# Mixer: two products of one pair issued one behind the other

## The chip, the cores and the metric

One core of a Trainium2 chip runs the whole kernel. The metric is device time in microseconds (us). Three runs of the kernel before took 2600.12 us in the median (2599.62 to 2602.09). One more execution was profiled; it took 2594.54 us, and its span, from the first to the last instruction, is 2592.7 us.

## The reference, cut to what matters

The program is two layers on 1024 tokens (4 batches of 256) of 512 features: a selective scan, a mixture of low-rank experts, a Mamba-2 mixer, and a quantised feed-forward network. The change is in the mixer, in the part that computes this, chunk by chunk:

```
proj = h @ in_proj_w.T                          # gate, hid, B, C and dt
hBC  = silu(causal_conv(proj[hid, B, C]))
hc   = hid * dt                                 # per head of 64 columns
M    = (C B^T) * exp(segsum(A dt))              # one 256x256 causal kernel per head
y    = M @ hc + Dp * hid
yg   = y * silu(gate);  normalised over groups of 1024 columns
out  = yg @ out_proj_w.T                        # 8192 -> 512
```

There are 128 heads of 64 columns in 8 groups of 16 heads. The kernel always takes two heads together, a pair: 8 pairs in a group, 64 in all.

## The kernel before, in words

All of the mixer's groups are one block, `mixer_groups` (L1355). Every engine has its own instruction list, written out by hand, in steps `s` from 0 to 72, nine to a group (`PS` = 9, `g = s // 9`, and r stands below for `s % 9`). In step r = 0 TensorE projects B and C of the group (`is_bc`), in r = 1 to 8 one pair: `hid` into hT and `gate` into sg. A step's projection is four blocks `proj(s, j, ...)` of 12 matmuls (L78 to L80, three float32r products for each of 4 k tiles), into a ring of 3 PSUM banks, mg_pb. j = 0 and 1 are the two halves of the tokens for the first 128 columns, 2 and 3 for the second.

Beside the projection of step s, the pair `p` that was projected in step s - 1 is worked off (`turned_pair`). There is such a pair in 64 of the steps; such a step is called a slot here. It does, in this order:

- `turn(p, h)`, L1598: four transposes of hT to mg_tb, for half h of the tokens. VectorE's `times_step` (L1731) makes mg_hc from them.
- ScalarE's `decay` (L1929, L1935) writes an exponential for each of 8 units u (batch b = u // 2, head u % 2) to mg_gb, and VectorE's `kernel_of` (L1740) multiplies it into the kernel mg_m, four buffers for the 8 units. `clamp` (L1756, L1758) and `clamped` (L1916, L1917) make its argument mg_nd.
- `y_mm(p, b)`, L1615 and L1619: the products of batch b, four matmuls of float32 with 64 columns each (eight in the records) from mg_m and mg_hc to mg_py. It waits for `kernel_of` of units 2b and 2b + 1. The kernels of units 4 and 5 wait for `y_mm(p, 0)`, those of 6 and 7 for `y_mm(p, 1)`, as these read the buffers that they overwrite.
- VectorE's `skip(p, h)` (L1765) reads mg_py behind the two products of half h; then GpSimd's `gated` (L1529) and `squares` (L1544, L1546) run.

The pairs of the group before are projected back by output tiles: `out_tile(g, m)`, 24 matmuls into mg_tb, eight tiles in a group, two in each of the steps r = 1 to 4 from the second group on. A tile needs VectorE's `low` (L1781), which needs ScalarE's `high` (L1944), which waits for the tile before. VectorE's `add` (L1789) takes the tile from mg_tb. So of the 64 slots 21 have two tiles (r = 2, 3, 4 in seven groups; r = 1 has no pair to work off), and 43 have none.

In r = 5 to 8 the next group's output weights are prepared (`high_weight` L1951 on ScalarE, `low_weight` L1794 on VectorE). Conv taps are L1885 (ScalarE, first tap) and L1713 (VectorE, three taps), silu is L1895, the gate L1902; GpSimd's `split` (L1517, L1519) makes high and low parts of the next weights, in the order shown in the listing. The order of VectorE in a slot with tiles is: times_step 0, kernels 0 and 1, times_step 1, low of tile 0, clamp 1, tap, kernels 2 and 3, three taps, kernels 4 and 5, clamp 3, two taps, add of tile 0, low of tile 1, skip 0, kernels 6 and 7, add of tile 1, skip 1.

Of the kernel before, what the change touches and what calls it, by code (L numbers as in the profile page):

```python
# [75 lines left out]
def mm3(pe, out, lhs, rhs, start, stop):  # L76

    pe.matmul(out, lhs[0], rhs[0], start=start, stop=False)  # L78
    pe.matmul(out, lhs[0], rhs[1], start=False, stop=False)  # L79
    return pe.matmul(out, lhs[1], rhs[0], start=False, stop=stop)  # L80
# [1274 lines left out]
def mixer_groups(nc, sem, sb, banks, I, xT, acc, cst, eps, acs_dram, tab_dram, yb, wogh, wogl, rs):  # L1355
# [11 lines left out]
    def is_bc(s):  # L1367
        return s % PS == 0

    def pair_of(s):  # L1370
        return s // PS * PAIRS + s % PS - 1
# [4 lines left out]
    def conv_n(s, j):  # L1376
        return s // PS * CONVS + (j if is_bc(s) else 4 + 2 * (s % PS - 1) + j)

    def turned_pair(s):

        return pair_of(s - 1) if s and not is_bc(s - 1) else None

    def out_tiles(s):

        g, r = divmod(s, PS)
        return [(g - 1, 2 * (r - 1)), (g - 1, 2 * (r - 1) + 1)] if g and s < NSTEP and 1 <= r <= 4 else []
# [17 lines left out]
    with ExitStack() as c:  # L1404
# [55 lines left out]
        with nc.Block() as block:  # L1460
# [104 lines left out]
            def _(pe):  # L1565
                n_out, n_hc = [0], [0]

                def proj(s, j, part):
                    if s >= NSTEP:
                        return  # L1570
                    if part == 0:
                        if j == 0:
                            pe.wait_ge(s_lo, s + 1)
                        t = 4 * s + j - len(pb)
                        if t >= 0:
                            s1, j1 = divmod(t, 4)
                            if is_bc(s1) or j1 < 2:
                                pe.wait_ge(s_cv, conv_n(s1, j1) + 1)
                            else:
                                pe.wait_ge(s_gt, 2 * pair_of(s1) + j1 - 1)  # L1580
                    n0, t0 = P * (j // 2), HALF * (j % 2)
                    out = pb[(4 * s + j) % len(pb)]
                    for k in (2 * part, 2 * part + 1):
                        i = mm3(pe, out[:], (wh[s % 2][:, k, n0:n0 + P], wl[s % 2][:, k, n0:n0 + P]),
                                (xT[0][:, k, t0:t0 + HALF], xT[1][:, k, t0:t0 + HALF]), k == 0, k == KD - 1)
                    if part:
                        i.then_inc(s_proj, 1)

                def turn(p, h):
                    s = step_of(p)  # L1590
                    pe.wait_ge(s_silu, conv_n(s, h) + 1)
                    if n_hc[0]:
                        pe.wait_ge(s_hc, n_hc[0])
                    if n_out[0]:
                        pe.wait_ge(s_acc, n_out[0])
                    for m in range(4):
                        mt = 4 * h + m
                        i = pe.transpose(tb[:, m * P:(m + 1) * P], hT[s % 2][:, mt * P:(mt + 1) * P], ident)  # L1598
                    i.then_inc(s_t, 1)
                    n_hc[0] = 2 * p + h + 1  # L1600

                def y_mm(p, b):
                    g, q = divmod(p, PAIRS)
                    h, o = b // 2, (b % 2) * SEQ
                    pe.wait_ge(s_m, p * U + 2 * b + 2)
                    pe.wait_ge(s_hc, 2 * p + h + 1)
                    if b % 2 == 0:
                        if p:
                            pe.wait_ge(s_y1, 2 * (p - 1) + h + 1)
                        if q == 0:  # L1610
                            pe.wait_ge(s_cbe, BATCH * (g + 1))
                    for hh in range(2):
                        r = slice(hh * HP, (hh + 1) * HP)
                        kern = mm[(2 * b + hh) % 4]
                        pe.matmul(py[h][r, o:o + SEQ], hc[:, 2 * b, r], kern[:, P:BLK], start=True, stop=False)  # L1615
                    for hh in range(2):
                        r = slice(hh * HP, (hh + 1) * HP)
                        kern = mm[(2 * b + hh) % 4]
                        pe.matmul(py[h][r, o + P:o + SEQ], hc[:, 2 * b + 1, r], kern[:, 0:P],  # L1619
                                  start=False, stop=True).then_inc(s_y, 1)  # L1620

                def shared_kernels(g):
                    s = g * PS
                    pe.wait_ge(s_silu, conv_n(s, 3) + 1)
                    if g:
                        pe.wait_ge(s_m, g * PAIRS * U)
                        pe.wait_ge(s_y1, 2 * g * PAIRS)
                    B, C = hT[s % 2], sg[s % 2]
                    for b in range(BATCH):
                        t = b * SEQ  # L1630
                        if g and cb_bank[b] is gb[1]:
                            pe.wait_ge(s_sd, g)
                        pe.matmul(cb_bank[b][:, P:BLK], B[:, t:t + P], C[:, t:t + SEQ], start=True, stop=True)
                        pe.matmul(cb_bank[b][:, 0:P], B[:, t + P:t + SEQ], C[:, t + P:t + SEQ],
                                  start=True, stop=True).then_inc(s_cb, 1)

                def square_sums(g):
                    pe.wait_ge(s_sq, 2 * (g + 1) * PAIRS)
                    pe.wait_ge(s_m, (g + 1) * PAIRS * U)
                    for n in range(MT):  # L1640
                        i = pe.matmul(gb[1][:, BLK + n:BLK + n + 1], ssq[:, n * P:(n + 1) * P],
                                      cst[:, C_ONE:C_ONE + 1], start=True, stop=True)
                    i.then_inc(s_ss, 1)

                def out_tile(g, m):
                    n = g * MT + m
                    pe.wait_ge(s_yl, n + 1)
                    if m == 0:
                        pe.wait_ge(s_wgl, (g + 1) * PAIRS)
                    if n:  # L1650
                        pe.wait_ge(s_acc, n)
                    pe.wait_ge(s_hc, n_hc[0])
                    for k in range(PAIRS):
                        last = mm3(pe, tb[:], (yh[:, k, :], yl[:, k, :]), (wogh[:, k, :], wogl[:, k, :]),
                                   k == 0, k == PAIRS - 1)
                    last.then_inc(s_out, 1)
                    n_out[0] = n + 1

                for s in range(NSTEP + 1):
                    p, outs = turned_pair(s), out_tiles(s)  # L1660
                    if p is not None:
                        turn(p, 0)
                        proj(s, 0, 0)
                        proj(s, 0, 1)
                        turn(p, 1)
                        proj(s, 1, 0)
                        proj(s, 1, 1)
                        y_mm(p, 0)
                        if outs:
                            out_tile(*outs[0])  # L1670
                        proj(s, 2, 0)
                        proj(s, 2, 1)
                        y_mm(p, 1)
                        proj(s, 3, 0)
                        proj(s, 3, 1)
                        if outs:
                            out_tile(*outs[1])
                        y_mm(p, 2)
                        y_mm(p, 3)
                        continue  # L1680
                    proj(s, 0, 0)
                    proj(s, 0, 1)
                    proj(s, 1, 0)
                    proj(s, 1, 1)
                    if outs:
                        out_tile(*outs[0])
                        square_sums(s // PS - 1)
                    proj(s, 2, 0)
                    proj(s, 2, 1)
                    if not is_bc(s):  # L1690
                        shared_kernels(s // PS)
                    proj(s, 3, 0)
                    if outs:
                        out_tile(*outs[1])
                    proj(s, 3, 1)
# [848 lines left out]
```

## Time and profile before

| | |
|---|---|
| median of 3 runs | 2600.12 us |
| the profiled execution | 2594.54 us, span 2592.7 us |
| TensorE busy | 2379.1 us, 92% |
| VectorE busy | 1842.3 us, 71% |
| ScalarE busy | 1503.6 us, 58% |
| GpSimd busy | 1208.3 us, 47% |
| mean granted TensorE clock | 0.964 |

The mixer's groups run from about 790 to 2240 us of the span. In the stretch from 1190 to 1390 us, 200 us long, TensorE was busy for 198.68 us at a granted clock of 1.00, VectorE for 140.19 us, ScalarE for 144.23 us and GpSimd for 97.20 us. A row of the timeline gives the start in us from the span's start, the duration, the engine, the line, the operation with its output and inputs, how many instructions are merged in it, and in brackets the idle time before it and what ended that. Matmuls overlap in the records, so the time that a block takes is read from the start of its first to the start of the next block's first.

### The profile page before, as it was taken

To read this page: it belongs to the slowest core of one execution; us is meant where nothing else is said; L and a number is where in the kernel's file an instruction comes from. 1 tells how busy PE (TensorE), PEld (TensorE's weight loads), DVE (VectorE), ACT (ScalarE), POOL (GpSimd) and SP (SyncE) were. 2 spreads that over 40 slices of the span, in tenths; PEclk is the share of its full clock that TensorE was granted. 3 is DMA by queue.
4 is the path that set the end of the run, shared out by engine and by line. 5 is a ranking of instruction groups with operands and counts; after the bars stand their busy time and mean duration, and the time that the engine had idled before them with its cause. 6 is when DMAs were issued, how large, how long until landed. Compare 5 with 4: busy or idle time off the path is not lost. (4 is left out here: it accounts for less than half of the span.)

```text
span 2592.7 us, 38284 instructions
## 1 busy us (share of the span) xinstructions
PE 2379.1 (92%) x13836; PEld 1920.2 (74%) x13836; DVE 1842.3 (71%) x3054; ACT 1503.6 (58%) x3207; POOL 1208.3 (47%) x780
## 2 busy tenths in 40 slices
PE   5979999977739999999999999999999999779997
PEld 4559999976527777777777777777777777569996
DVE  4558878875437876875866866966857857597777
ACT  2364474444326966866966956857867858632221
POOL 1128777774224653644643634635624635442212
PEclk9989999998859999999999999999999999889999
DMA  2020020010112322312312312312313323201010
GB/s 82 26 66 2 1 66 1 1 53 34 37 68 82 130 71 71 117 62 74 110 58 80 117 55 81 114 54 89 98 57 101 90 61 94 95 25 50 32 43 33
DMA packets 108540, 167.42 MB, mean 65 GB/s; under 512 B 9488, under 2 KB 77456, under 8 KB 107328
## 3 DMA queue, kind: packets, MB, share of 16 engines
q1 hardware_dynamic: 108352, 164.97, 20.2%
q8 instruction: 111, 1.82, 0.3%
q14 instruction: 77, 0.63, 0.1%
HBM read 158.58 MB, written 6.36 MB: 64 GB/s over the span
## 5 line engine op out<-in xcount | busy, mean ns | idle before, releaser
L78 PE MATMUL mg_pb<-xTh,mg_wh 128*128 128x512 f32 x1152 | 479.3, 416 | 16.7 <-POOL mg_wl L1519 16.7
L1529 POOL TENSOR_TENSOR mg_y<-mg_hT,mg_sg 128x512 f32<-128x512 f32 x128 | 187.7, 1466 | 598.2 <-DVE mg_hT L1765 598.2
L79 PE MATMUL mg_pb<-xTl,mg_wh 128*128 128x512 f32 x1152 | 453.7, 394 | 0.0
L80 PE MATMUL mg_pb<-xTh,mg_wl 128*128 128x512 f32 x1152 | 452.2, 393 | 0.0
L1713 DVE SCALAR_TENSOR_TENSOR mg_hT<-mg_pb,mg_cw,mg_hT 128x510 f32<-128x510 f32 (+2 forms) x432 | 318.8, 742 | 31.3 <-ACT mg_hT L1885 22.6
L603 DVE TENSOR_TENSOR_SCAN o<-ss_da,ss_dbx 128x1024 f32<-128x1024 f32 x128 | 290.3, 2281 | 55.4 <-PE ss_dbx L684 29.7
L1740 DVE TENSOR_TENSOR mg_m<-mg_gb,mg_cb 128x384 f32<-128x384 f32 x512 | 265.6, 550 | 71.4 <-ACT mg_gb L1935 68.1
L684 PE MATMUL ss_dbx<-ss_diag,ss_uT 128*128 128x128 f32 x2048 | 254.6, 278 | 21.7 <-DVE o L603 20.0
L78 PEld LDWEIGHTS mg_pb<-xTh,mg_wh 128*128 128x128 f32 x1152 | 217.2, 189 | 75.8 <-issue 19.2
L684 PEld LDWEIGHTS ss_dbx<-ss_diag,ss_uT 128*128 128x128 f32 x2048 | 241.4, 194 | 27.4 <-DVE o L603 26.2
L80 PEld LDWEIGHTS mg_pb<-xTh,mg_wl 128*128 128x128 f32 x1152 | 217.3, 189 | 51.2
L79 PEld LDWEIGHTS mg_pb<-xTl,mg_wh 128*128 128x128 f32 x1152 | 217.9, 189 | 38.5
L546 ACT ACTIVATE ss_da<-dt,ss_na 128x510 f32<-128x510 f32 x256 | 169.5, 714 | 128.3 <-DVE o L603 128.3
L640 POOL TENSOR_TENSOR ss_pr<-o,ss_c 128x1024 f32<-128x1024 f32 x86 | 204.1, 2374 | 49.6 <-PE ss_zT L695 32.6
L1935 ACT ACTIVATE mg_gb<-mg_nd 128x256 f32<-128x256 f32 x512 | 189.6, 370 | 54.8 <-DVE mg_nd L1758 54.8
L1929 ACT ACTIVATE mg_gb<-mg_abc,mg_tabs 128x128 f32<-128x128 f32 x512 | 183.1, 358 | 23.1 <-DVE mg_m L1740 22.0
L1519 POOL TENSOR_TENSOR mg_wl<-mg_ws,mg_wh 128x1024 fp32r<-128x1024 f32 x72 | 177.4, 2464 | 6.0
L78 PE MATMUL mg_tb<-mg_wogh,mg_yh 128*128 128x512 f32 x448 | 180.0, 402 | 0.0
L79 PE MATMUL mg_tb<-mg_wogl,mg_yh 128*128 128x512 f32 x448 | 177.1, 395 | 0.0
L80 PE MATMUL mg_tb<-mg_wogh,mg_yl 128*128 128x512 f32 x448 | 177.0, 395 | 0.0
L1615 PE MATMUL mg_py<-mg_m,mg_hc 128*64 128x256 f32 x1024 | 165.6, 402 | 9.7 <-DVE mg_m L1740 9.6
L1789 DVE SCALAR_TENSOR_TENSOR o<-mg_tb,mg_rs,o 128x512 f32<-128x512 f32 x56 | 41.8, 747 | 179.5 <-PE mg_tb L80 179.5
(322 smaller groups left out, 5379.8 us busy)
## 6 DMA issues: line engine op xcount, KB each, us to landing
mg_abc<-acs_rows SPq DMA_DIRECT2D x256, 256.0 KB, 3.4
mg_ws<-in_w_in SPq DMA_DIRECT2D x72, 512.0 KB, 3.6
mg_wos<-in_w_out SPq DMA_DIRECT2D x64, 256.0 KB, 3.7
ss_c<-c_rows SPq DMA_DIRECT2D x8, 1024.0 KB, 5.7
ff_ws<-in_w SPq DMA_DIRECT2D x7, 1024.0 KB, 4.8
x<-in_x SPq DMA_DIRECT2D x16, 256.0 KB, 5.1
ip_ws<-in_w_in SPq DMA_DIRECT2D x8, 512.0 KB, 3.4
ff_w2s<-in_w SPq DMA_DIRECT2D x7, 512.0 KB, 6.3
```

What stands on the lines that cost most here:

```text
L78: pe.matmul(out, lhs[0], rhs[0], start=start, stop=False)
L79: pe.matmul(out, lhs[0], rhs[1], start=False, stop=False)
L80: return pe.matmul(out, lhs[1], rhs[0], start=False, stop=stop)
L603: dve.tensor_tensor_scan(hh[i % RH], da[i % 2][:], dbx[i % 2][:], 0.0, ALU.mult, ALU.add).then_inc(s_h, 1)
L640: pool.tensor_tensor(pr[i % RP], two(hh[i % RH]), crow[:, n, :].unsqueeze(1).to_broadcast([P, 2, HALF]), ALU.mult).then_inc(s_pr, 1)
L684: ins = pe.matmul(dbx[i % 2][:, a * HALF + m * P:a * HALF + (m + 1) * P], uT[kk % 2][:, a, m, :], diag[:, n, m, :], start=True, stop=True)
L1519: pool.tensor_tensor(wl[s % 2][:], ws[:], wh[s % 2][:].bitcast(F32), ALU.subtract).then_inc(s_lo, 1)
L1529: pool.tensor_tensor(yb[:, p % RING, t], hT[s % 2][:, t], sg[s % 2][:, t], ALU.mult).then_inc(s_y2, 1)
L1713: i = dve.scalar_tensor_tensor(out=d3, in0=s3, scalar=w[:, TAPS - 1 - k:TAPS - k], in1=d3, op0=ALU.mult, op1=ALU.add)
L1740: dve.tensor_tensor(mm[u % 4][:], gb[u % 2][:, 0:BLK], cbt[:, u // 2, :], ALU.mult).then_inc(s_m, 1)
L1929: act.activation(gb[u % 2][:, 2 * P:BLK], abc[(BATCH * p + b) % 3][:, hh, P:SEQ], ACT.Exp, bias=tabs[g % 2][:, 2, 2 * b, 2 * q + hh:2 * q ...
L1935: act.activation(gb[u % 2][:, 0:2 * P], nd[u % 4][:], ACT.Exp, scale=1.0 if by_dve(p, b) else -1.0).then_inc(s_e, 1)
```

## The change

Only TensorE's list is changed. In every slot `y_mm(p, 1)` moves from behind the third projection block to directly behind `y_mm(p, 0)`; and in the slots with output tiles `y_mm(p, 0)` moves behind the first of them. No instruction is added or removed.

```
@@ -1665,12 +1665,12 @@
                         turn(p, 1)
                         proj(s, 1, 0)
                         proj(s, 1, 1)
-                        y_mm(p, 0)
                         if outs:
                             out_tile(*outs[0])
+                        y_mm(p, 0)
+                        y_mm(p, 1)
                         proj(s, 2, 0)
                         proj(s, 2, 1)
-                        y_mm(p, 1)
                         proj(s, 3, 0)
                         proj(s, 3, 1)
                         if outs:
```

## Rows read from the trace of the kernel before

**Rows 1.** The page: each engine's busy us (share of the span), instructions.
```profile
PE 2379.1 (92%) x13836; PEld 1920.2 (74%) x13836; DVE 1842.3 (71%) x3054; ACT 1503.6 (58%) x3207; POOL 1208.3 (47%) x780
```

**Rows 2.** Waits of the mixer's stretch: engine, line, releaser, total us, times, longest.
```profile
PE mg_py L1615 <- DVE mg_m L1740: 9.6, 19, 1.1
```

**Rows 3.** Timeline, TensorE, slot with tiles, 1200 to 1228 us: blocks' first instructions.
```profile
1200.91 0.65 PE L1615 MATMUL mg_py<-mg_m,mg_hc 128*64 128x256 f32 x4
...
1202.37 0.66 PE L1598 MATMUL mg_tb<-cst,mg_hT 128*128 128x128 f32 x4
...
1208.93 0.65 PE L1615 MATMUL mg_py<-mg_m,mg_hc 128*64 128x256 f32 x4
...
1209.73 0.50 PE L78 MATMUL mg_tb<-mg_wogh,mg_yh 128*128 128x512 f32 x1
...
1215.42 0.40 PE L78 MATMUL mg_pb<-xTh,mg_wh 128*128 128x512 f32 x1
...
1218.24 0.65 PE L1615 MATMUL mg_py<-mg_m,mg_hc 128*64 128x256 f32 x4
...
1219.04 0.50 PE L78 MATMUL mg_pb<-xTh,mg_wh 128*128 128x512 f32 x1
...
1221.93 0.40 PE L78 MATMUL mg_tb<-mg_wogh,mg_yh 128*128 128x512 f32 x1
...
1227.63 0.65 PE L1615 MATMUL mg_py<-mg_m,mg_hc 128*64 128x256 f32 x4
```

**Rows 4.** Timeline, TensorE, slot without tiles: third projection block, then a product.
```profile
1252.01 0.50 PE L78 MATMUL mg_pb<-xTh,mg_wh 128*128 128x512 f32 x1
...
1255.00 0.65 PE L1615 MATMUL mg_py<-mg_m,mg_hc 128*64 128x256 f32 x4
```

**Rows 5.** Timeline, VectorE, the slot of rows 3: kernels 4, 5; add; low; skip.
```profile
1212.65 1.01 DVE L1740 TENSOR_TENSOR mg_m<-mg_gb,mg_cb 128x384 f32<-128x384 f32 x2
...
1215.80 0.74 DVE L1789 SCALAR_TENSOR_TENSOR o<-mg_tb,mg_rs,o 128x512 f32<-128x512 f32 x1
1216.87 1.30 DVE L1781 TENSOR_TENSOR mg_yl<-mg_y,mg_yh 128x256 fp32r<-128x256 f32 x2 [0.33 <-ACT mg_yh L1944]
1219.18 0.75 DVE L1765 SCALAR_TENSOR_TENSOR mg_hT<-mg_hT,mg_dp,mg_py 128x512 f32<-128x512 f32 x1 [1.02 <-PE mg_py L1619]
```

**Rows 6.** Timeline, r = 2, two groups: first tile's low parts (VectorE) against first product.
```profile
967.96 1.22 DVE L1781 TENSOR_TENSOR mg_yl<-mg_y,mg_yh 128x1024 fp32r<-128x1024 f32 x1
968.81 0.65 PE L1615 MATMUL mg_py<-mg_m,mg_hc 128*64 128x256 f32 x4
...
1341.38 1.29 DVE L1781 TENSOR_TENSOR mg_yl<-mg_y,mg_yh 128x512 fp32r<-128x512 f32 x2
1342.22 0.65 PE L1615 MATMUL mg_py<-mg_m,mg_hc 128*64 128x256 f32 x4
```

**Rows 7.** Timeline of r = 5 to 7: VectorE, ScalarE, GpSimd, VectorE, TensorE.
```profile
1242.20 0.74 DVE L1794 SCALAR_TENSOR_TENSOR mg_wogl<-mg_wos,mg_gn,mg_wogh 128x512 fp32r<-128x512 f32 x1
...
1243.32 0.60 ACT L1902 ACTIVATE mg_sg<-mg_pb 128x512 f32<-128x512 f32 x1 [1.26 <-PE mg_pb L80]
1247.68 2.39 POOL L1519 TENSOR_TENSOR mg_wl<-mg_ws,mg_wh 128x1024 fp32r<-128x1024 f32 x1
1248.35 2.27 DVE L1794 SCALAR_TENSOR_TENSOR mg_wogl<-mg_wos,mg_gn,mg_wogh 128x512 fp32r<-128x512 f32 x1
...
1275.61 0.65 PE L1615 MATMUL mg_py<-mg_m,mg_hc 128*64 128x256 f32 x4 [0.38 <-DVE mg_m L1740]
```

**Rows 8.** Timeline of r = 0 and r = 1: kernels 6, 7; last product; first tile.
```profile
1306.65 1.01 DVE L1740 TENSOR_TENSOR mg_m<-mg_gb,mg_cb 128x384 f32<-128x384 f32 x2
...
1308.11 0.60 PE L1615 MATMUL mg_py<-mg_m,mg_hc 128*64 128x256 f32 x4
...
1311.11 3.32 DVE L1781 TENSOR_TENSOR mg_yl<-mg_y,mg_yh 128x512 fp32r<-128x512 f32 x2
...
1314.48 0.19 PEld L78 LDWEIGHTS mg_tb<-mg_wogh,mg_yh 128*128 128x128 f32 x1 [0.31 <-DVE mg_yl L1781]
```

More of the change, by code:

```diff
@@ L1667, in _ @@
                         proj(s, 1, 1)
-                        y_mm(p, 0)
                         if outs:
                             out_tile(*outs[0])
+                        y_mm(p, 0)
+                        y_mm(p, 1)
                         proj(s, 2, 0)
                         proj(s, 2, 1)
-                        y_mm(p, 1)
                         proj(s, 3, 0)
```

## The prediction

> **What bounds the kernel now.** I read the page first, then the busy times by stretches of 200 us, then the waits, and then the timeline of each engine, slot by slot. The page says that TensorE is busy for 2379.1 us, 92% of the span [rows 1]. In the mixer's stretch it hardly stops. Between 800 and 2240 us its waits for a kernel mg_m come to 9.6 us in 19 cases [rows 2], and nothing else but a few waits at a transpose stands beside them. So the mixer goes by TensorE's list in most slots, and there a tenth of a microsecond taken out of a slot is taken out of the time. But the waits aren't spread evenly. Slot by slot, TensorE runs without a stall in r = 2 to 6 of the seven groups with tiles, and stalls in r = 7, in r = 8, and at a transpose in r = 0. In the timeline such a stall is the row at 1275.61 us, where the last product waits 0.38 us for VectorE [rows 7]. In these slots a chain of ScalarE, VectorE and GpSimd sets the pace, and what TensorE saves ahead of the stall it only waits longer.
>
> **What a pair of products side by side saves.** A lone `y_mm` takes from 1208.93 to 1209.73 us, 0.80 us [rows 3]. Batches 2 and 3, already side by side, take 1200.91 to 1202.37, 1.46 us and not 1.60 [rows 3]: 0.14 saved inside. The rest is at the borders. A projection block with a product on both sides takes 1252.01 to 1255.00, 2.99 us [rows 4]; with a product ahead and a tile behind 1219.04 to 1221.93, 2.89 us; with a tile ahead and a product behind 1215.42 to 1218.24, 2.82 us [rows 3]. So a product behind a block costs it 0.10 us and a product ahead of it 0.17, and a block with neither should take 2.72. A tile takes 5.69 us with a product ahead (1209.73 to 1215.42) and 5.70 with one behind (1221.93 to 1227.63) [rows 3], so it keeps its time when the product changes sides.
>
> The Trainium skill has a rule for this border (TensorEngine Tiling (Array Packing), Key Properties): a change of the tiling mode, as from 128-column to 64-column weights, drains TensorE. The trace agrees in kind, with 0.10 and 0.17 us per border; by the rule alone every slot would gain, which is my second rival.
>
> Slot with tiles, from the end of the second block to the second tile. Before: 0.10 + 0.80 + 5.69 + 2.82 + 0.80 + 2.89 = 13.10 us. After: tile 5.70, pair 1.46, block 2.89, block 2.72 = 12.77. Saved 0.33 us.
> Slot without tiles. Before: 0.80 + 2.99 + 0.80 + 2.99 = 7.58. After: 1.46 + 2.89 + 2.82 = 7.17. Saved 0.41 us.
>
> **Slots with tiles: what is late now.** Two things have to hold. First, the tile now starts where the product did, 0.8 us sooner, and needs the low parts there. In r = 3 and 4 they are ready 0.6 to 0.7 us before that (in all 14 slots, from the same rows as rows 6), so these slots keep their 0.33: 14 x 0.33 = 4.6 us gained. In r = 2 they are not. There `low` ends at 967.96 + 1.22 = 969.18, where the product began at 968.81 and the tile could start 0.10 before that [rows 6]: 0.47 us too late. In the groups where the ring of mg_y wraps and `low` is cut in two, it ends at 1341.38 + 1.29 = 1342.67 against 1342.22 [rows 6]: 0.55 late. That `low` stands behind a transpose, kernels 0 and 1 and ScalarE's exponentials, all of it started by TensorE at the end of r = 1, so it does not move. I add 0.06 us from the end of `low` to the matmul and 0.10 for a tile that starts without its weights loaded ahead; the tile at 1314.48 shows such a start, 0.05 us behind VectorE's 1311.11 + 3.32 [rows 8]. So r = 2 changes by 0.33 - 0.63 = -0.30 us in three groups and by 0.33 - 0.71 = -0.38 in four: 2.4 us lost.
>
> Second, kernels 4 and 5 wait for the product of batch 0, which now ends behind the tile. Before, VectorE did them while the tile ran, at 1212.65, and its list was in order up to `add` at 1215.80 [rows 5]. Now everything from 1212.65 on, 3.15 us of kernels, clamps and taps, comes behind the product, and then `add` 0.67 and `low` 1.30 of the second tile. A single product's reader starts 0.94 us after its start (1218.24 [rows 3] to 1219.18 [rows 5]). From the first tile's end: 0.94 + 3.15 + 0.67 + 1.30 = 6.06 us until the second tile's low parts are there. TensorE comes to that tile after 1.46 + 2.89 + 2.72 = 7.07. A margin of 1.0 us, so nothing is paid, in 21 slots. Nor is GpSimd in the way in those microseconds: it waits for `skip(p, 0)`, which now comes about 3 us later behind `low`. Its own work then (7.2 us up to the end of `split`) still ends just before the next `skip(p, 1)`. ScalarE's gate waits for the last block, before as after. The DMA queue waits for `split` with the next weights, which are wanted some 15 us later.
>
> **Slots without tiles.** `y_mm(p, 1)` now needs kernels 2 and 3 directly behind `y_mm(p, 0)`. They are ready 2.35 us ahead in r = 5, 1.7 us in r = 0, 0.3 us in r = 6, and 0.0 to 0.2 us late in r = 7 and 8 (VectorE's second row of kernels against TensorE's product, slot by slot); there the wait only moves from the last product to the second.
>
> In r = 5 the 0.41 us brings ScalarE's second gate forward, which waits 1.26 us for its block [rows 7]. But I don't count it. In r = 6 VectorE's `low_weight` takes 2.27 us in place of 0.74, and ends with GpSimd's 1247.68 + 2.39 [rows 7]: it is held until that instruction is over. GpSimd gets there from `skip(p, 0)` of r = 5 in VectorE's list, which waits for nothing of TensorE's within the slot. Brought forward by 0.41 us, `low_weight` would start at 1247.94, still behind 1247.68. So the end of it stands, and kernels, clamps and exponentials up to the stalls of r = 7 and 8 with it. r = 5 to 8: 0.
>
> The Trainium skill puts it as a lock (SBUF — State Buffer, Who interferes with whom): a VectorE instruction with two SBUF inputs and a GpSimd one that reads SBUF exclude each other, and the later waits until the other is through. The trace agrees: 2.27 against 0.74 us. Without the lock the saving of r = 5 would pass on, which is my first rival.
>
> In r = 0 TensorE restarts from the chain's stall, and saves 0.41 us until the last product. That starts at 1308.11, kernels 6 and 7 end at 1306.65 + 1.01 = 1307.66 [rows 8], 0.45 us before; so 0.4 or a bit less, 0.35, is kept. In r = 1 the first tile then waits for `low`. Where that is cut in two it is the bound already (3.32 us, then 0.05 us to the weights [rows 8]), and nothing is gained; in the other three groups 1.1 us are free. 3 x 0.35 = 1.05 us. The first group has no tiles, and stalls in most slots behind the same chain: 0, at most 0.4.
>
> **Sum.** 4.6 - 2.4 + 1.05 = 3.3 us less. The profiled execution would take 2594.5 - 3.3 = 2591.2 us; the runs' median stands 5.6 us above it, and I take the same difference off: 2600.1 - 3.3 = 2596.8 us. A change of under 0.2% (5.2 us) is about what a measurement of this kernel can't tell from none.
>
> **Rivals.**
> 1. The saving in r = 5 passes on (VectorE's held instruction slips by with ScalarE's 0.41 us): 7 x 0.41 = 2.9 us more, 6.2 in all: 2593.9 us. For it: ScalarE waits 1.26 us for TensorE there. Against: the hold ends with GpSimd. If the instruction slipped in ahead of GpSimd's, up to 2.27 - 0.74 = 1.5 us would be won in each group, 11 us with the rest 14: 2586. It would have to start 0.67 us earlier, and has 0.41.
> 2. Every slot saves: 21 x 0.33 + 43 x 0.41 = 24.6 us: 2575.5. Against it speak the stalls in r = 7, 8 and 0, that no product's place removes.
> 3. Slower: the second tile comes late. If VectorE's row behind the first tile takes over 1.0 us more than 6.06, TensorE stands in 21 slots. A `low` held by GpSimd took 3.32 us in place of 1.30 [rows 8], 2.0 more, so 1.0 us a slot, 21 us: 2600.1 - 3.3 + 21 = 2618. Against it: GpSimd has nothing to do there until `skip`.
> 4. The border is no saving (another wait fills it), and only r = 2's stall stays, 0.6 us in 7 groups: 2600.1 + 4 = 2604.
>
> **How the numbers follow.** The forecast has 0.57, rival 1 has 0.15 at 2593.9 and 0.08 at 2586, rival 2 has 0.03, rival 3 has 0.10, rival 4 has 0.07, half of it within the band. Faster by over 0.2% (below 2594.9): 0.14 of the first, 0.08, 0.03 and a tail of the forecast, 0.28. Slower (above 2605.3): 0.12. Within: 0.60. The range for 8 in 10 is 2589 to 2604; it takes in rivals 1 (first form) and 4, and leaves out 2, 3 and the second form of 1.
>
> **What would show it.** In the changed kernel a slot r = 3 or 4 should take 26.4 us from transpose to transpose in place of 26.7, r = 2 27.0 in place of 26.65, with the first tile's weights waiting for VectorE mg_yl. The pair of batches 0 and 1 should take 1.46 us. The stalls of TensorE for mg_m should grow by about 0.4 us in each of the weight slots, from 9.6 us in all to over 15. VectorE's wait for a tile (`add`) should turn into one for mg_py at kernel 4. I am wrong if the second tile waits for mg_yl, if `low_weight` in r = 6 takes 0.74 us, or if r = 5 to 8 get shorter.

## The result, and the profile after

| | before | after |
|---|---|---|
| median | 2599.87 us (12 runs) | 2586.02 us (12 runs, 2583.44 to 2593.55) |
| ratio | | 0.9957, 95% interval 0.9944 to 0.9969 |
| profiled execution | 2594.54 us, span 2592.7 | 2593.34 us, span 2591.5 |
| mean granted TensorE clock | 0.964 | 0.961 |

The changed kernel is faster by 0.43%, 11 us by the ratio. 2596.8 us was predicted, 2589 to 2604 as the range; the measured time lies below it.

The two profiled executions differ by 1.2 us only, and this is the first thing to clear up. The mixer's first slot (the first transpose, L1598) starts at 801.19 us before and at 810.94 after: this execution lost 9.7 us ahead of the mixer, where nothing was changed; why is not shown. In the 13 traces of this case that start lies between 800.4 and 810.9 us, and not by kernel (the changed kernel in a second trace 808.9, two kernels made from the old order 808.9 and 803.2). So ends of spans say little here, and I read stretches: from the first slot's first transpose to the last slot's it is 1424.34 us before and 1414.67 after. That is 9.7 us less, and agrees with the runs. It falls into two parts:

| from transpose to transpose | before | after | change |
|---|---|---|---|
| first group (r = 2 to the next group's r = 2) | 161.11 us | 155.01 us | -6.10 |
| of it the slot r = 2 | 15.53 | 15.05 | -0.48 |
| of it the slot r = 3 | 19.98 | 16.03 | -3.95 |
| of it the slot r = 4 | 18.15 | 16.36 | -1.79 |
| of it the slot r = 5 | 15.62 | 16.10 | +0.48 |
| of it the slot r = 0 with the step r = 1 | 42.85 | 42.49 | -0.36 |
| all later groups up to the last slot | 1263.23 | 1259.66 | -3.57 |
| a slot r = 3 or 4 with tiles | 26.71 | 26.35 | -0.36 |
| a slot r = 2 with tiles | 26.66 | 26.91, 26.98 | +0.25, +0.32 |
| slots r = 5 to 8, second group | 63.66 | 63.65 | 0 |

The second part was forecast. Of the first group's 6.10 us only the 0.36 in r = 0 was: this is one of the three groups that keep the saving of r = 0, as the low parts of their first tile are not cut in two. The other 5.74 us stand in r = 3 and r = 4, as r = 5 gives back what r = 2 saves. The engines' line of the page after, and TensorE's waits from 810 to 2226 us (line, releaser, total us, times, longest):

```profile
PE 2369.0 (91%) x13836; PEld 1929.4 (74%) x13836; DVE 1839.2 (71%) x3054; ACT 1508.9 (58%) x3207; POOL 1207.6 (47%) x780
```
```profile
PE mg_py L1615 <- DVE mg_m L1740: 15.0, 26, 0.8
PE mg_tb L78 <- DVE mg_yl L1781: 3.8, 11, 0.5
PE mg_tb L1598 <- DVE mg_hc L1731: 2.2, 3, 1.1
```

The same stretch in the trace before:

```profile
PE mg_py L1615 <- DVE mg_m L1740: 7.4, 16, 0.6
PE mg_tb L1598 <- DVE mg_hc L1731: 5.4, 3, 2.7
```

The wait for a kernel mg_m is 15.0 us in place of 7.4 (over the longer stretch of [rows 2] it is 17.2 in place of 9.6). New is the wait of an output tile for its low parts, 3.8 us in 11 cases. These are the two prices that were forecast. The third line is the surprise: the transposes wait 2.2 us in place of 5.4, in 3 cases each.

The slots with tiles, in the timeline of VectorE in r = 3 and of TensorE in r = 2:

```profile
1192.31 1.02 DVE L1740 TENSOR_TENSOR mg_m<-mg_gb,mg_cb 128x384 f32<-128x384 f32 x2 [2.87 <-PE mg_py L1619]
...
1195.46 0.74 DVE L1789 SCALAR_TENSOR_TENSOR o<-mg_tb,mg_rs,o 128x512 f32<-128x512 f32 x1
1196.12 1.29 DVE L1781 TENSOR_TENSOR mg_yl<-mg_y,mg_yh 128x256 fp32r<-128x256 f32 x2
```
```profile
1159.21 0.50 PE L78 MATMUL mg_tb<-mg_wogh,mg_yh 128*128 128x512 f32 x1 [0.45 <-DVE mg_yl L1781]
```

VectorE now idles 2.87 us at kernels 4 and 5 for the product, as it did not in [rows 5]. But the row is worked off by 1196.12 + 1.29 = 1197.41, and the second tile starts at 1198.38, so 0.97 us are free. In r = 2 the first tile stands 0.45 us for `low`, as [rows 6] let one expect.

### The profile page after: what moved, and what is told of

The parts are those of the page before. It is cut to its first block and busy times, and to the rows that moved or that the text cites. A ratio compares the mean times of both kernels' runs of the same rounds, so it can differ in the third digit from the quotient of the medians.

```text
span 2591.5 us, 38284 instructions
## 1 busy us (share of the span) xinstructions
PE 2369.0 (91%) x13836; PEld 1929.4 (74%) x13836; DVE 1839.2 (71%) x3054; ACT 1508.9 (58%) x3207; POOL 1207.6 (47%) x780
## 5 line engine op out<-in xcount | busy, mean ns | idle before, releaser
L78 PE MATMUL mg_pb<-xTh,mg_wh 128*128 128x512 f32 x1152 | 472.3, 410 | 16.9 <-POOL mg_wl L1519 16.9
L1615 PE MATMUL mg_py<-mg_m,mg_hc 128*64 128x256 f32 x1024 | 164.9, 401 | 17.3 <-DVE mg_m L1740 17.2
L1885 ACT ACTIVATE mg_hT<-mg_pb,mg_cbias,mg_cw 128x512 f32<-128x512 f32 x144 | 110.4, 766 | 87.5 <-PE mg_pb L80 83.3
```

## Where the first group's 6 us come from

The rows of before that I had not weighed: VectorE in the first group from the end of r = 2 on, then GpSimd in the same microseconds.

```profile
816.86 0.75 DVE L1765 SCALAR_TENSOR_TENSOR mg_hT<-mg_hT,mg_dp,mg_py 128x512 f32<-128x512 f32 x1 [0.84 <-PE mg_py L1619]
817.53 1.05 DVE L1756 TENSOR_SCALAR mg_nd<-mg_abc,mg_tabs 128x128 f32<-128x128 f32 x1
818.50 1.09 DVE L1758 TENSOR_SCALAR mg_nd<-mg_abc,mg_tabs 128x128 f32<-128x128 f32 x1
819.50 0.28 DVE L1756 TENSOR_SCALAR mg_nd<-mg_abc,mg_tabs 128x128 f32<-128x128 f32 x1
819.70 2.37 DVE L1758 TENSOR_SCALAR mg_nd<-mg_abc,mg_tabs 128x128 f32<-128x128 f32 x1
```
```profile
816.10 1.27 POOL L1529 TENSOR_TENSOR mg_y<-mg_hT,mg_sg 128x512 f32<-128x512 f32 x1 [11.05 <-DVE mg_hT L1765]
817.45 1.04 POOL L1540 TENSOR_TENSOR mg_ssq<-mg_y 128x512 f32<-128x512 f32 x1
818.46 1.05 POOL L1517 TENSOR_SCALAR mg_wh<-mg_ws 128x1024 fp32r<-128x1024 f32 x1
819.59 2.39 POOL L1519 TENSOR_TENSOR mg_wl<-mg_ws,mg_wh 128x1024 fp32r<-128x1024 f32 x1
```

A clamp that nothing holds takes 0.28 us. Three of these four take 1.05, 1.09 and 2.37, each until the GpSimd instruction under way is over. The last of them comes 0.11 us behind the start of GpSimd's 2.39 us. `times_step` stands behind it, and TensorE's second transpose needs that. VectorE started this row when TensorE's last product let it (0.84 us of waiting), while GpSimd's was started by `skip(p, 0)` at 815.28, which had no wait for TensorE. So TensorE decides by how much the two are apart. The same place after:

```profile
826.14 0.75 DVE L1765 SCALAR_TENSOR_TENSOR mg_hT<-mg_hT,mg_dp,mg_py 128x512 f32<-128x512 f32 x1 [0.37 <-PE mg_py L1619]
826.80 0.42 DVE L1756 TENSOR_SCALAR mg_nd<-mg_abc,mg_tabs 128x128 f32<-128x128 f32 x1
827.14 0.27 DVE L1758 TENSOR_SCALAR mg_nd<-mg_abc,mg_tabs 128x128 f32<-128x128 f32 x1
827.34 1.06 DVE L1756 TENSOR_SCALAR mg_nd<-mg_abc,mg_tabs 128x128 f32<-128x128 f32 x1
828.32 1.09 DVE L1758 TENSOR_SCALAR mg_nd<-mg_abc,mg_tabs 128x128 f32<-128x128 f32 x1
```
```profile
825.85 1.29 POOL L1529 TENSOR_TENSOR mg_y<-mg_hT,mg_sg 128x512 f32<-128x512 f32 x1 [11.05 <-DVE mg_hT L1765]
827.21 1.10 POOL L1540 TENSOR_TENSOR mg_ssq<-mg_y 128x512 f32<-128x512 f32 x1
828.28 1.05 POOL L1517 TENSOR_SCALAR mg_wh<-mg_ws 128x1024 fp32r<-128x1024 f32 x1
829.41 2.38 POOL L1519 TENSOR_TENSOR mg_wl<-mg_ws,mg_wh 128x1024 fp32r<-128x1024 f32 x1
```

VectorE's wait for the product is 0.37 in place of 0.84 us, so its row stands 0.47 us sooner against GpSimd's (0.29 behind its first instruction, before 0.76). The first two clamps, of 0.42 and 0.27 us, are through before GpSimd's second instruction holds the third for 1.06. The fourth is held by the third instruction for 1.09 and ends at 829.41, just as the long one starts. The four clamps together, from the start of the first to `times_step` behind them, take 2.52 us (826.80 to 829.32) in place of 4.46 (817.53 to 821.99): 1.94 us of holding are gone. The Trainium skill (SBUF — State Buffer, Who interferes with whom) has the rule behind it: `tensor_scalar` can take the pair of ports that GpSimd uses, and whoever comes second waits for the whole instruction. The trace agrees, with 2.37 us for a clamp of 0.28.

But r = 3 is 3.95 us shorter, not 1.94. TensorE's rows show the rest: the second transpose and its wait, before and after, and then the time from that transpose to the first product, with the clock (a row gives the stretch, its length, the busy us and instructions of TensorE's matmuls and weight loads, VectorE, ScalarE and GpSimd, then the granted clock, the DMA share and GB/s).

```profile
822.81 0.63 PE L1598 MATMUL mg_tb<-cst,mg_hT 128*128 128x128 f32 x4 [2.68 <-DVE mg_hc L1731]
830.15 0.63 PE L1598 MATMUL mg_tb<-cst,mg_hT 128*128 128x128 f32 x4 [0.74 <-DVE mg_hc L1731]
```
```profile
822.81:827.72 4.91, 4.91 (x17) 3.69 (x17) 4.46 (x8) 4.30 (x13) 1.44 (x2) 0.65 0.56 162
830.15:833.46 3.31, 3.31 (x16) 2.53 (x17) 2.93 (x6) 2.90 (x9) 3.23 (x3) 1.00 0.36 110
```

The wait is 1.94 us shorter, as VectorE's row is. Behind the long wait the same transpose and block took 4.91 us in place of 3.31, because the granted clock was 0.65 and not 1.00; from 824.00 to 825.50 us it was 0.50, the lower of TensorE's two levels (1.2 GHz; 1.00 is 2.4). That is 1.60 us. The pair side by side gives the last 0.4. In r = 4 the wait falls from 2.37 to 1.06 us, 1.31 less, the clock is 1.00 in both, and the pair gives 0.47: 1.79 together. So a held clamp costs its holding, and sometimes a stretch at half clock behind it. How long a wait has to be for that is not shown: the clock stayed at 1.00 behind 2.37 us here.

This was read from two traces. The experiments had to show that the order does it, and not the later start of that execution.

## The experiments

All are timed against the kernel before; slots and groups are read from the traces. The first four use one edit with another condition each, shown against the changed kernel:

```
+                        paired = <condition>
+                        if not paired:
+                            y_mm(p, 0)
                         if outs:
                             out_tile(*outs[0])
-                        y_mm(p, 0)
-                        y_mm(p, 1)
+                        if paired:
+                            y_mm(p, 0)
+                            y_mm(p, 1)
                         proj(s, 2, 0)
                         proj(s, 2, 1)
+                        if not paired:
+                            y_mm(p, 1)
```

**The first group alone**, `paired = p < PAIRS`:

> The new order in the slots of the first group alone (pairs 0 to 7), the old order in all others. Theory L (first group): there VectorE's clamps of batch 1 are held by GpSimd's instructions, the last by the 2.4 us of the low weight parts; TensorE's 0.4 us bring it ahead of that instruction, so r = 3 falls from 20.0 to about 16.0 us and r = 4 from 18.2 to 16.4: about 6 us less than before, ratio 0.9977. Rival R (the profiled execution after was another kind of execution, and the first group's gain came with its late start): no change here, ratio 1.000 and r = 3 at 20.0 us.

Measured 0.9973 (0.9961 to 0.9985). r = 3 takes 16.07 us, r = 4 16.30, the group 155.05; the later groups take 1263.39. The 6 us belong to the order in these eight slots.

**All but the first group**, `paired = p >= PAIRS`:

> The new order in all slots but those of the first group. Theory L: only what the steady groups gave between the two profiles, 1263.2 against 1259.7 us from the second group's r = 2 to the end: 3.5 us less, ratio 0.9987; the first group as before, r = 3 at 20.0 us. Rival R: the whole gain is in these groups or in all stages, about 11 us, ratio 0.9957.

Measured 0.9985 (0.9974 to 0.9996). The later groups take 1259.77 us; the first 162.15, with r = 3 at 20.04 and r = 4 at 19.65, where the trace before had 18.15. That is not the clamp, which is held for 2.38 us in both: the transpose waits 2.32 us, and the 4.91 us behind it ran at a clock of 0.65, as in r = 3. (In the run of the weight slots, below, the clock stayed at 1.00 behind the same 2.32 us, and r = 4 took 18.07.) The two parts, 0.27% and 0.15%, come to 0.42% of the 0.43%.

**One slot**, `paired = p == 0`:

> The new order in one slot alone, that of pair 0. Theory L: the saved 0.4 us of this slot bring the held clamp of the next one ahead of GpSimd's instruction, so r = 3 of the first group falls from 20.0 to 16.0 us; r = 4 is held as before (18.2) or held less, since its own phase depends on the slot of pair 1: 4 to 6 us less for one product moved, ratio 0.998. Rival: a slot gives what it saves itself, 0.4 us, ratio 1.000.

Measured 0.9987 (0.9976 to 0.9999). r = 3 falls to 16.50 us, 3.5 us less for 0.4 us saved by TensorE in the slot before. But r = 4 rises to 20.28, and the group is 158.79: 2.3 us less, not the 4 to 6 expected. From that r = 4, VectorE's rows (the first clamp, left out, is held for 1.38 us, the second for 1.08) and GpSimd's long instruction:

```profile
832.11 0.75 DVE L1771 SCALAR_TENSOR_TENSOR mg_hT<-mg_hT,mg_dp,mg_py 128x512 f32<-128x512 f32 x1 [1.89 <-PE mg_py L1619]
...
835.27 2.35 DVE L1764 TENSOR_SCALAR mg_nd<-mg_abc,mg_tabs 128x128 f32<-128x128 f32 x1
```
```profile
835.16 2.38 POOL L1519 TENSOR_TENSOR mg_wl<-mg_ws,mg_wh 128x1024 fp32r<-128x1024 f32 x1
```

The slot r = 3 has the old order here, VectorE waits 1.89 us for its last product, and the same pattern is back, the last clamp 0.11 us behind the start of the long instruction again. The transpose waits 2.99 us for it, and the clock behind that is 0.65 here too. A slot's phase, how far VectorE's row and GpSimd's stand apart, follows the order in the slot before.

**The weight slots of the later groups**, `paired = p >= PAIRS and p % PAIRS in (3, 4, 5, 6)`, 28 slots:

> The new order in r = 5 to 8 of the seven later groups alone, 28 slots. Theory (the chain of VectorE, ScalarE and GpSimd sets these slots): nothing, ratio 1.000; r = 5 takes 15.1 us, and r = 6 gives it back, 15.9. Rival (the saving adds up): 28 x 0.41 = 11.5 us less, ratio 0.9956.

Measured 0.9998 (0.9986 to 1.001). r = 5 takes 15.13 us in place of 15.58, r = 6 15.88 in place of 15.57, r = 7 16.34 in place of 16.17. The later groups take 1263.32 us. No saving in 28 slots, as the sum had it. How r = 6 gives it back is seen in the changed kernel: VectorE's `low_weight` starts 0.22 us behind GpSimd's instruction in place of 0.67, is longer by the time gained, 2.74 us in place of the 2.27 of [rows 7], and ends with it as before.

```profile
1250.69 2.74 DVE L1794 SCALAR_TENSOR_TENSOR mg_wogl<-mg_wos,mg_gn,mg_wogh 128x512 fp32r<-128x512 f32 x1
```
```profile
1250.47 2.40 POOL L1519 TENSOR_TENSOR mg_wl<-mg_ws,mg_wh 128x1024 fp32r<-128x1024 f32 x1
```

**Taking the holding away**, in the old order (shown against the kernel before) and in the new (the same line of the changed kernel). ScalarE makes the clamps of batch 1 in the first group, so that VectorE has none beside GpSimd's long instruction there:

```
-        return b == 3 or b == 1 and not new_out_weights(step_of(p) + 1)
+        return b == 3 or b == 1 and p >= PAIRS and not new_out_weights(step_of(p) + 1)
```

> The order of before; only the clamps of batch 1 in the first group go to ScalarE, where they are never held by GpSimd. Theory L (held clamps stall r = 3 and 4 there): the first group falls from 161.1 us (r = 2 of the first group to r = 2 of the second) to about 155, with r = 3 and 4 near 16 us, without any product moved: ratio 0.9977. Rival (the stall is TensorE's or the weights'): 161 us, ratio 1.000. ScalarE gets 1.2 us more in three slots.

Measured 0.9974 (0.9961 to 0.9986). r = 3 takes 15.58 us, r = 4 15.57, the group 154.54, without a product moved. The edit takes the clamps' own work off VectorE as well as the holding, but that is little: four clamps that nothing holds take 0.78 us from the first's start (829.63 to 830.41 in the trace before), against the 4.46 of the held ones. The other 3.68 us are holding, more than the 2.68 us that TensorE waited.

> The changed kernel with the same clamps on ScalarE. Theory L: the moved products gain nothing any more in the first group beyond their own tenths: group at 154 to 155 us as in the kernel above, ratio 0.9955 to the kernel before, the same as the changed kernel. Rival (the two gains are independent and add): 149 us, ratio 0.9933.

Measured 0.9959 (0.9942 to 0.9975); the group 154.55 us. With the clamps out of the way the moved products are worth 0.0 us in the first group, and with them 6.1. That settles it: the 6 us came from the held clamps, what TensorE waited for them and the clock that it lost behind one of the waits, and the order only freed them.

**The first tile of r = 2.** Low parts first, against the changed kernel; the diff is shortened here and below, and in the second one ScalarE's edit, the same again, is left out:

```
 # VectorE                          # ScalarE
 times_step(p, 0)                  +if s % PS == 2: high(*outs[0])
+if s % PS == 2: low(*outs[0])      decay(p, 0)
 kernel_of(p, 0)                    decay(p, 1)
 kernel_of(p, 1)                   -high(*outs[0])
 times_step(p, 1)                  +if s % PS != 2: high(*outs[0])
-low(*outs[0])
+if s % PS != 2: low(*outs[0])
```

> The changed kernel, and in r = 2 the first tile's high and low parts ahead of the decays and kernels of units 0 and 1 on ScalarE and VectorE. Theory (r = 2's tile waits for its low parts only): r = 2 falls from 26.9 to 26.3 us as r = 3 and 4, seven times 0.6 = 4.3 us less than the changed kernel, ratio 0.9940 to the kernel before. Rival (kernels 0 to 3, now 1.2 us later, become late for the product or the taps): 26.6 us or more, 2 us or nothing, ratio 0.995.

Measured 0.9954 (0.9938 to 0.9971), and r = 2 at 26.78 and 26.88 us: 0.1 us less, not 0.6. Neither theory held. The tile's first matmul, VectorE's rows ahead of it, and GpSimd's instruction beside `low`:

```profile
1156.64 0.47 PE L78 MATMUL mg_tb<-mg_wogh,mg_yh 128*128 128x512 f32 x1 [0.36 <-DVE mg_hc L1731]
```
```profile
1151.59 3.13 DVE L1781 TENSOR_TENSOR mg_yl<-mg_y,mg_yh 128x256 fp32r<-128x256 f32 x2 [0.55 <-ACT mg_yh L1947]
1154.74 1.16 DVE L1740 TENSOR_TENSOR mg_m<-mg_gb,mg_cb 128x384 f32<-128x384 f32 x2
1155.82 0.68 DVE L1731 TENSOR_TENSOR mg_hc<-mg_tb,mg_tabs 128x512 f32<-128x512 f32 x1
```
```profile
1151.17 2.39 POOL L1519 TENSOR_TENSOR mg_wl<-mg_ws,mg_wh 128x1024 fp32r<-128x1024 f32 x1
```

The tile writes the bank mg_tb that `times_step(p, 1)` still reads, and now it waits for that. In the changed kernel `times_step` was not late: it ended 5.74 us after the slot's first transpose (1157.93 against 1152.19 us), and `low` 6.96. The edit itself made it late. `low`, moved ahead, came under GpSimd's long instruction and took 3.13 us in place of 1.29, so kernels 0 and 1 and `times_step` came later, and `times_step` ended at 6.79 (1156.50 against 1149.71). That is the same holding as in the first group. Both edits in one kernel, this and the clamps:

> Both edits on the changed kernel: high and low parts first in r = 2, and the first group's clamps of batch 1 on ScalarE. If both hold, 4.3 us from the first and up to 1 us from the second below the changed kernel: ratio 0.9937. If the clamps on ScalarE lengthen the first group, 0.995.

Measured 0.9962 (0.9947 to 0.9977): first group 154.48 us, later groups 1259.01, against 155.01 and 1259.66 of the changed kernel. Both small gains are in the trace, the runs can't show them, and the 0.9937 hoped for is missed.

With `times_step(p, 1)` ahead of kernels 0 and 1 as well, in r = 2 (what I expected still has it late in the changed kernel, which the rows above refute; the edit removes the delay that moving `low` alone brings):

```
 times_step(p, 0)
 if s % PS == 2:
     low(*outs[0])
+    times_step(p, 1)
 kernel_of(p, 0)
 kernel_of(p, 1)
-times_step(p, 1)
 if s % PS != 2:
+    times_step(p, 1)
     low(*outs[0])
```

> The changed kernel; in r = 2 ScalarE makes the first tile's high parts first, and VectorE the low parts and the second times_step ahead of kernels 0 and 1. In the run with the low parts alone first, the tile was released by times_step (mg_hc, which frees the bank mg_tb), 0.1 us earlier than before. Theory: both were late, each behind kernels 0 and 1; with both ahead r = 2 takes 26.3 us in place of 26.9, 4 us less than the changed kernel, ratio 0.9942. Rival: kernels 0 to 3 become late for the products or taps, 26.6 us or more.

Measured 0.9939 (0.9923 to 0.9955), r = 2 at 26.29 us in both kinds of groups, later groups 1255.15 us: 4.5 us less than the changed kernel. `low` is held as long as before, but nothing that the tile needs stands behind kernels 0 and 1. VectorE's rows, and the tile's matmul, its wait gone:

```profile
1145.99 3.13 DVE L1781 TENSOR_TENSOR mg_yl<-mg_y,mg_yh 128x256 fp32r<-128x256 f32 x2 [0.54 <-ACT mg_yh L1948]
1149.04 0.68 DVE L1731 TENSOR_TENSOR mg_hc<-mg_tb,mg_tabs 128x512 f32<-128x512 f32 x1
```
```profile
1150.53 0.40 PE L78 MATMUL mg_tb<-mg_wogh,mg_yh 128*128 128x512 f32 x1
```

**Beside it on the same chip**, the changed kernel again and one with the old order in r = 2 of the later groups (`paired = not (outs and s % PS == 2)`):

> The changed kernel itself, unchanged, beside the two others on one chip. If the first group's gain belongs to the order, r = 3 takes 16.0 us and r = 4 16.3 again, wherever in the span the first slot starts (800 to 811 us in the traces so far), and the ratio is 0.996. If it belonged to a late start, an execution that starts at 801 us would show 20 and 18 us.

Measured 0.9943 (0.9926 to 0.996). First slot at 808.89 us, r = 3 at 16.01, r = 4 at 16.40. The trace again starts late, so it doesn't exclude a late start by itself. The other traces do. Two kernels with the new order in r = 2 and 3 start at 803.45 and 803.53 us, and r = 3 takes 16.06 and 16.04 in them; the run of the weight slots, with the old order there, starts at 803.20, and r = 3 takes 20.04. The slot alone started at 800.40, the earliest of all, and its r = 3 fell to 16.50.

> The changed kernel with the order of before in the seven slots r = 2 that have tiles. Theory (there the move costs more than the pair saves): these slots go back from 26.9 to 26.98 us to 26.66, 2.1 us less in all than the changed kernel, ratio 0.9949 to 0.9955. Rival (the lateness is made up later in the group): group length unchanged, 186.2 us from the second group's r = 2 to the third's.

Measured 0.995 (0.9934 to 0.9965). r = 2 back at 26.66 us, later groups 1257.43, 2.2 us less than the changed kernel's 1259.66. On that chip the three kernels' medians are 2583.08, 2586.94 and 2583.95 us, and their intervals overlap: which of them is the fastest is shown by their traces (1414.51, 1412.38 and 1410.11 us from the first to the last slot) and not by the times.

## Why the prediction was wrong, step by step

- A pair side by side takes 1.46 us and the borders 0.10 and 0.17: right. The pair behind a tile is at 1165.00 with 1.45 us to the next block; r = 3 and 4 save 0.36 us (0.33 forecast), r = 5 0.46 (0.41).
- r = 2 loses by the tile's late low parts: right in place and size, 0.25 and 0.32 us lost (0.30 and 0.38 forecast), and the tile waits for mg_yl, as forecast.
- The second tile keeps 1.0 us of margin: right, 0.97.
- r = 5 to 8 give nothing, because a held instruction ends with GpSimd: right, 63.66 and 63.65 us, and 0.9998 for these slots alone.
- r = 0 keeps 0.35 us in three groups: right, 0.36, 0.34 and 0.33. The first of them is the first group, so its 0.36 belongs to this step and not to the one that failed.
- **"The first group has no tiles, and stalls in most slots behind the same chain: 0, at most 0.4."** This step failed, and it alone: 5.7 us, in r = 3 and 4. The steps forecast at 3.3 us measured 3.9. The chain in the first group is not the same. In r = 6 the held instruction comes too late by 0.67 us to slip ahead; in the first group's r = 3 it came 0.11 us too late, and the phase moved by 0.47. I had worked out such a slip for `low_weight` (the second form of rival 1), with the 0.67 us that it would need, and had not looked for held instructions in the one group whose slots have another row. The sign was in the waits of the trace before: what the prediction calls "a few waits at a transpose" holds three for VectorE, 5.4 us together and up to 2.7, more than the whole sum of 3.3, and two of them are r = 3 and 4 of the first group. The half clock behind such a wait, 1.6 us, stood in no term either.
- The second form of rival 1 stands at 2586 us, and 2586.02 was measured. That is luck: its `low_weight` did not slip ahead (2.74 us in r = 6, and nothing gained in r = 5 to 8). Only its mechanism, a held instruction that slips by, is what happened, at another instruction and in two slots.
- The band followed from this: with the 9.7 us that the mixer is shorter, the change is clear of 5.2.

## What to carry to other kernels

Where two engines hold each other up for whole instructions, a stall is a matter of phase: a saving of 0.4 us on a third engine freed 3.5 us in one slot here, and nothing in 28 others. List every instruction that takes longer than its kind (here the clamps, 0.28 against up to 2.38 us), take the distance from its start to the start of what holds it, and compare that with the shift that the change makes, in each kind of slot and not in the steady one only. And before moving a late operand's instruction ahead, look at what it will then stand beside and what it pushes back: `low` moved into a GpSimd instruction's time, and pushed back the instruction that freed the tile's bank.

## What the runs showed of the hardware

- The start of the mixer varied by 10 us between executions of the same code ahead of it (800.4 to 810.9 us), so two profiles' spans can hide a change of 0.4%. From the second group on the same code repeats within 0.3 us: 1263.23 to 1263.51 us in the four traces with the old order there, 1259.56 to 1259.77 in the four with the new one.
- VectorE's clamp held by GpSimd's instruction at 818.46 us (1.05 us long) ended 0.08 us behind it, at 819.59, and one clamp of 0.28 us (819.50) was through before the next, at 819.70, was held by the GpSimd instruction that had started at 819.59.
- Behind waits of 2.3 to 3.0 us TensorE's granted clock over the next transpose and block was 0.65 in five cases (waits of 2.32, 2.68, 2.70, 2.71 and 2.99 us) and 1.00 in two (2.32 and 2.37 us); transpose and block took 1.6 us more at 0.65.
